# First layer's attention: two phases of eight heads per batch instead of four of four, three score banks, and a ring of three one-bank second-pass buffers

### What does this kernel compute?

```python
q = _heads(query, Wq, bq); k = _heads(key, Wk, bk); v = _heads(value, Wv, bv)
scale = 1.0 / jnp.sqrt(jnp.float32(D))
scores = jnp.einsum('bhsd,bhtd->bhst', q, k) * scale
scores = jnp.where(mask == 0, jnp.float32(-1000000000000.0), scores)
probs = jax.nn.softmax(scores, axis=-1)
ctx = jnp.einsum('bhst,bhtd->bhsd', probs, v)
ctx = ctx.transpose(0, 2, 1, 3).reshape(query.shape[0], -1, E)
return ctx @ Wp.T + bp
```

### What was edited?

A batch is worked in two phases of eight heads instead of four of four. The first pass has three banks (`ps_s`) instead of two and issues one score at a time between second-pass steps. The second pass works on two heads and one bank of 512 columns per step, in a ring of three (`ps_p`), where a step had four heads and two banks, in a ring of two. The second pass and the values run two heads at a time. The first three scores of the next batch are issued in the last three steps of a batch. The next batch's keys are projected and split earlier; SP stores the parts before it loads the queries, and it loads both after POOL has cleared the second quad of the first phase. The maximum is raised twice per batch, for 16 columns each time.

```diff
-STEPS0 = KT + 1
-PER0 = QUADS * STEPS0
-LATER = ((2, 3, 4), (5, 6), (7,), ())
+PAIRS0 = 4 * KT
+PHASE0 = PAIRS0 + 4
+PER0 = 2 * PHASE0
+TILES0 = 2 * HQ
...
-        ps_s = [a.ps(f"ps_s{i}", [P, W]) for i in range(2)]
-        ps_p = [a.ps(f"ps_p{i}", [P, 2, W]) for i in range(2)]
+        ps_s = [a.ps(f"ps_s{i}", [P, W]) for i in range(3)]
+        ps_p = [a.ps(f"ps_p{i}", [P, 2, S]) for i in range(3)]
...
 # SP, window
+                sp.wait_ge(sem["k_split"], ONE + done + 1)
+                sp.wait_ge(sem["k_stacked"], ONE + done * STACK)
+                sp.dma_start(k_parts.rearrange("c p k -> p c k"), parts[:, 0, :, :]).then_inc(sem["k_stored"], 16)
-                sp.wait_ge(sem["m_zeroed"], ONE + done * QUADS + 1)
+                sp.wait_ge(sem["m_zeroed"], ONE + done * QUADS + 2)
                 for g, group in enumerate(Q_GROUPS):
...
-                sp.wait_ge(sem["k_split"], ONE + done + 1)
-                sp.wait_ge(sem["k_stacked"], ONE + done * STACK)
-                sp.dma_start(k_parts.rearrange("c p k -> p c k"), parts[:, 0, :, :]).then_inc(sem["k_stored"], 16)
                 sp.wait_ge(sem["k_stored"], ONE + (done + 1) * 16)
...
 # POOL, window
-                clear_max(done, LAST, 1 - half, 0)
+                clear_max(done, 2, 1 - half, 0)
+                split_keys(done + 1)
+                clear_max(done, 3, 1 - half, 1)
...
-                clear_max(done, 0, half, 1)
-                split_keys(done + 1)
-                clear_max(done, 1, half, 2)
-                clear_max(done, 2, half, 3)
+                clear_max(done, 0, half, 2)
+                clear_max(done, 1, half, 3)
...
 # PE
-            def values(quad, half, k, after):
+            def values(quad, half, k, pair, after):
                 pe.wait_ge(sem["p_act"], after)
-                for i in range(4):
+                for i in (2 * pair, 2 * pair + 1):
...
+                for f in range(2):
+                    mask = maskT[:, wi] if f else mask_kept
+                    side = half if f else 1 - half
+                    for i in range(PAIRS0):
+                        g, k, pair = i // (2 * KT), i // 2 % KT, i % 2
+                        if i == 0:
+                            one_score(done, half, f * TILES0 + 3)
+                        if i < 12:
+                            one_score(done, half, f * TILES0 + i + 4)
+                        elif i > 12 and f == 0:
+                            one_score(done, half, TILES0 + i - 13)
+                        elif i > 12:
+                            first_scores(done + 1, 1 - half, i - 13)
+                        shifted_scores(done, mask, (2 + 2 * f) % QUADS + g, side, k, pair, at_shifted(f, i))
...
+                        if i == 1:
+                            turn_max(done, done * 2 + f, f, (6 + 4 * f) % 8)
+                        if i == 3:
+                            turn_max(done, done * 2 + f, f, (7 + 4 * f) % 8)
+                        if i == PAIRS0 - 2:
+                            turn_max(done, done * 2 + f + 1, f, 4 * f)
+                            turn_max(done, done * 2 + f + 1, f, 4 * f + 1)
...
 # DVE, window
-                for f in range(QUADS):
-                    for j in range(HQ):
-                        reduce_one(wi, f, j)
-                    raise_max(done, f, b)
...
+                for i in range(TILES0):
+                    reduce_one(wi, i)
+                    if i == 13:
+                        merge(at, 0, done * 2 + 1)
+                raise_max(done, 0, b)
+                for i in range(TILES0):
+                    reduce_one(wi, TILES0 + i)
+                    if i == 12:
+                        merge(at, 1, done * 2 + 2)
+                        with dve.If(finish != 0):
+                            give_heads(at, dve.snap(n_given))
+                raise_max(done, 1, b)
+                with dve.If(finish != 0):
+                    add_to_x(b, dve.snap(n_given))
```

More of the change, by code:

```diff
@@ L404, in l0_attention @@
         v = a.sb("v", [P, 2, KT, H0, DV])
-        masked = a.sb("masked", [P, 2, W], BF16)
+        masked = a.sb("masked", [P, 3, W], BF16)
         probsT = [a.sb("probsT", [P, KT, 4, S])[:], spare.rearrange("p (k i r) e -> p k i (r e)", k=KT, i=4)]
@@ L432, in l0_attention @@
         CHUNKS = NT * P // W
-        LAST = QUADS - 1
         def windows(eng):
@@ L456, in l0_attention, with at_shifted, at_turn, free_slot @@
         Q_STACK = len(Q_GROUPS) * 16
[L458 to L462, removed]
+        def at_shifted(f, i):
+            return f * PHASE0 + i + (i >= 2) + (i >= 4) + 2 * (i == PAIRS0 - 1)
+        def at_turn(f, pair):
+            return f * PHASE0 + (at_shifted(0, 1) + 1, at_shifted(0, 3) + 1, at_shifted(0, PAIRS0 - 2) + 1,
+                                 at_shifted(0, PAIRS0 - 2) + 2)[(pair + 2) % 4]
+        def free_slot(step):
+            return max(step - 2, 0)
         @block.sync
@@ L497, in _ @@
             each_window(sp, live, last, n, window)
-            sp.wait_ge(sem["ctxT_ps"], ONE + sp.snap(n))
+            end = sp.snap(n)
+            sp.wait_ge(sem["k_stacked"], ONE + sp.snap(end * STACK))
+            sp.wait_ge(sem["q_stacked"], ONE + sp.snap(end * Q_STACK))
+            sp.sem_inc(sem["k_stacked"], STACK)
+            sp.sem_inc(sem["q_stacked"], Q_STACK)
+            sp.wait_ge(sem["ctxT_ps"], ONE + end)
             sp.dma_start(ctx_sb[:], ctx_rows[START[-1]:START[-1] + W, :].rearrange(
@@ L540, in clear_max @@
                 none = zeros[SHIFTED, :].unsqueeze(1).broadcast_to([PARTS0, 4, S])
-                pool.wait_ge(sem["p_ps"], ONE + done * PER0 + at_shifted(quad, KT - 1) + 1)
+                pool.wait_ge(sem["p_ps"], ONE + done * PER0 + at_shifted(nth // 2, KT * 2 * (nth % 2 + 1) - 1) + 1)
                 pool.tensor_tensor(q_st[SHIFTED, half, 4 * quad:4 * quad + 4, :], none, none,
@@ L574, in _ @@
             pe.wait_ge(sem["q_sb"], ONE + CHUNKS)
-            pe.wait_ge(sem["state_ready"], ONE + 1)
+            pe.wait_ge(sem["state_ready"], ONE + 2)
             pe.wait_ge(sem["rows_set"], ONE + 7)
@@ L592, in project_values @@
                 mm.then_inc(sem["v_ps"], 1)
[L594 to L601, removed]
-                          start=True, stop=True).then_inc(sem["s_ps"], 1)
@@ L604, in turn_max @@
[L604 to L609, removed]
-                for j in range(HQ):
-                    i, t = j % 4, j // 4
-                    mm = pe.matmul(slot[:, i, t * P:(t + 1) * P], neg_m[:, quad * HQ + j, :], ident_bf[:], start=True,
-                                   stop=True, tile_position=(0, ROWS0))
-                mm.then_inc(sem["p_ps"], 1)
@@ L616, in shifted_scores, with one_score @@
[L616 to L626, removed]
+            def one_score(done, half, i):
+                h, t = i // HQ * 4 + i % 4, i % HQ // 4
+                free = i - 2 if i > 2 else (-1, 0, 0)[i]
+                pe.wait_ge(sem["s_sb"], ONE + done * 2 * TILES0 + free)
+                pe.matmul(ps_s[i % 3][:], q_st[:, half, h, t * P:(t + 1) * P], k_st[:, half, h, :],
+                          start=True, stop=True).then_inc(sem["s_ps"], 1)
@@ new lines, in first_scores, with turn_max @@
+            def first_scores(done, half, i):
+                if i == 0:
+                    pe.wait_ge(sem["k_stacked"], ONE + (done + 1) * STACK)
+                    pe.wait_ge(sem["q_stacked"], ONE + (done + 1) * Q_STACK)
+                    pe.wait_ge(sem["m_zeroed"], ONE + done * QUADS + 2)
+                one_score(done, half, i)
+            def turn_max(done, ready, f, pair):
+                step = at_turn(f, pair % 4)
+                pe.wait_ge(sem["m_ready"], ONE + ready)
+                pe.wait_ge(sem["p_act"], ONE + done * PER0 + free_slot(step))
+                for c in range(2):
+                    for t in range(QT):
+                        column = pair // 2 * HQ + t * 4 + pair % 2 * 2 + c
+                        mm = pe.matmul(ps_p[step % 3][SHIFTED, c, t * P:(t + 1) * P], neg_m[:, column, :], ident_bf[:],
+                                       start=True, stop=True, tile_position=(0, ROWS0))
+                mm.then_inc(sem["p_ps"], 1)
@@ new lines, in shifted_scores @@
+            def shifted_scores(done, mask, quad, half, k, pair, step):
+                pe.wait_ge(sem["p_act"], ONE + done * PER0 + free_slot(step))
+                bank = ps_p[step % 3]
+                pe.matmul(bank[:], ident_bf[:], mask[:, k, :].unsqueeze(1).broadcast_to([P, 2, S]), start=True,
+                          stop=False)
+                for c in range(2):
+                    h = 4 * quad + 2 * pair + c
+                    mm = pe.matmul(bank[:, c, :], k_st[:, half, h, k * P:(k + 1) * P], q_st[:, half, h, :],
+                                   start=False, stop=(c == 1))
@@ L636, in values @@
                                    tile_position=(0, 32 * i))
-                if k == KT - 1:
+                if k == KT - 1 and pair == 1:
```

(167 more changed lines are left out.)

### What does the profiler show before the change?

The page is one execution under the profiler, slowest core; times in us unless marked ns, Lnnn a source line. Parts: engine busy times, 40 slices in busy tenths (PEclk is TensorE's granted clock), DMA queues, the critical chain, the costliest instruction groups (busy, mean ns, idle before and its releaser), DMA issues. The chain is left out here.

```text
span 2694.6 us, 40091 instructions
## 1 busy us (share of the span) xinstructions
PE 1818.4 (67%) x10908; PEld 1102.2 (41%) x10909; DVE 1148.4 (43%) x3835; ACT 877.8 (33%) x1400; POOL 423.1 (16%) x298
## 2 busy tenths in 40 slices
PE   2247888888888882699999953435666666337771
PEld 1023333333333331477777733425444544224440
DVE  3725555555555652333333324454334334352221
ACT  3024444444444441144444422323323323112110
POOL 1622223222222320000000002333000000004004
PEclk8568899899889995599999986766778878659885
DMA  2123222322322212000000032200100010411112
GB/s 61 48 49 52 42 42 44 50 36 42 52 42 42 46 15 74 0 1 0 0 0 0 0 125 79 93 16 3 34 21 19 20 37 20 153 37 38 39 41 69
DMA packets 89571, 106.56 MB, mean 40 GB/s; under 512 B 12116, under 2 KB 71670, under 8 KB 87286
## 3 DMA queue, kind: packets, MB, share of 16 engines
q1 hardware_dynamic: 82678, 91.14, 14.8%
q10 hardware_dynamic: 4608, 8.39, 0.8%
q0 software_dynamic: 2048, 4.20, 0.6%
HBM read 70.15 MB, written 33.55 MB: 38 GB/s over the span
## 5 line engine op out<-in xcount | busy, mean ns | idle before, releaser
L874 DVE CUSTOM_DVE_ANT_0 masked<-ps_s,mask_bf 128x512 bf16<-128x512 f32 x512 | 339.2, 690 | 321.6 <-PE ps_s L601 309.8
L601 PE MATMUL ps_s<-k_st,q_st 128*128 128x512 bf16 x512 | 193.4, 426 | 148.8 <-DVE m_win L874 89.6
L1160 DVE SCALAR_TENSOR_TENSOR x_sb<-e_ps_y,weight,x_sb 128x128 f32 x512 | 144.2, 344 | 310.9 <-PE e_ps_y L1112 310.9
L1112 PEld LDWEIGHTS e_ps_y<-w,e_hid 128*128 128x128 f32 x2048 | 247.5, 192 | 57.4 <-issue 30.6
L1145 ACT ACTIVATE e_hid<-e_ps_h,b 128x512 f32<-128x512 f32 x256 | 174.8, 687 | 242.9 <-PE e_ps_h L1099 238.4
L1112 PE MATMUL e_ps_y<-w,e_hid 128*128 128x128 f32 x2048 | 248.0, 275 | 0.0
L542 POOL TENSOR_TENSOR q_st<-a_zeros 3x1024 bf16<-3x1024 f32 x64 | 120.7, 1887 | 640.8 <-PE ps_p L625 640.8
L625 PE MATMUL ps_p<-q_st,k_st 128*128 128x256 bf16 x1040 | 213.6, 290 | 0.0
L1099 PE MATMUL e_ps_h<-xlnT,w 128*128 x448 | 210.8, 593 | 0.0
L796 ACT ACTIVATE xln<-ps_p 128x1024 f32<-128x1024 f32 x132 | 135.2, 1024 | 206.7 <-PE ps_p L625 205.9
L796 ACT ACTIVATE probsT<-ps_p 128x1024 f32<-128x1024 f32 x128 | 131.1, 1024 | 187.8 <-PE ps_p L625 187.0
(11 more groups left out here) (328 smaller groups left out, 2908.0 us busy)
## 6 DMA issues: line engine op xcount, KB each, us to landing
k_st<-k_parts SPq DMA_DIRECT2D x128, 128.0 KB
q_st<-q_parts SPq DMA_DIRECT2D x32, 192.0 KB
k_parts<-parts SPq DMA_DIRECT2D x16, 384.0 KB, 2.5
ctx_sb<-in_ctx SPq DMA_DIRECT2D x17, 256.0 KB, 15.7
sorted_x<-zeros SPq DMA_DIRECT2D x8, 512.0 KB, 5.1
sorted_y<-zeros SPq DMA_DIRECT2D x8, 512.0 KB, 5.1
c_rows<-in_ctx SPq DMA_DIRECT2D x16, 256.0 KB, 2.9
v_scratch<-c_v_out ACTq DMA_DIRECT2D x16, 256.0 KB, 2.1
```

Source lines behind the costliest of these rows:

```text
L601: pe.matmul(ps_s[j % 2][:], q_st[:, half, h, t * P:(t + 1) * P], k_st[:, half, h, :], start=True, stop=True).then_inc(sem["s_ps"], 1)
L874: dve.tensor_tensor_reduce(masked[:, j % 2, :], ps_s[j % 2][:], mask_bf[:, j // 4, wi, :], 1.0, NO_MAX, ALU.add, ALU.max, m_win[:, c:c + 1 ...
L1112: mm = pe.matmul(ps_y[e % 2][:, t, :], hid[:, e % 2, half, t * P:(t + 1) * P], w2[:, e, half, :], start=(half == 0), stop=(half == 1))
L1160: dve.scalar_tensor_tensor(x_t, ps_y[e % 2][:, t, :], w_t, x_t, ALU.mult, ALU.add).then_inc(y_added, 1)
```

### What were the times without the change?

| | |
|---|---|
| time, median of 3 runs (lowest, highest) | 2697.98 us (2694.13, 2699.0) |
| profiled execution: its time, its span | 2696.35 us, 2694.6 us |
| busy over the span: PE, weight load, DVE, ACT, POOL | 1818.4, 1102.2, 1148.4, 877.8, 423.1 us |
| 600 to 868 us (five batches of this attention): PE, DVE, ACT, POOL | 221.66, 152.41, 120.92, 65.46 us |
| granted PE clock in that stretch | 0.91 of full speed |

### What did the forecast say?

A loop through the key transfer bounds attention: clear to keys falls from 28.8 to 22.6 us, first score to clear grows from 24.6 to about 32, so 18 us more over 16 batches: 2715 us, range 2655 to 2765.

### Did it help?

Run time went up by 2.4%.

The kernel after took 2766.2 us (median of 4 runs, 2753.13 to 2767.77) beside 2698.49 us of the kernel before (4 runs): 1.0244 times as long, 95% interval 1.0211 to 1.0277. The profiled spans are 2694.6 and 2765.0 us, 70.4 us apart.

A forecast was written before the change was run, and what follows sets the result against it.

The forecast's parts named there:

- the 18 us forecast for the attention: Attention's 16 batches: the loop becomes 54.6 us, 1.1 us more per batch, 18 us more in all.
- the transfer is in the loop: Attention: a batch's period is a loop through the key transfer; keys land 18.9 us after their first issue.
- moving split and store out of the loop gains 6.2 us per batch: Second quad's clear to the keys' landing: 22.6 instead of 28.8 us, as split and store end before that clear.
- three steps, two turns of maxima and a head projection: First score to clear: this work now comes first, as the first score stands three steps earlier; about 4.9 us more.
- the values, two heads at a time, cost about 3.5 us more per phase: Values: four ran in 0.55 us, two need some 0.45, and bf16/f32 changes double; about 3.5 us more a phase.
- the period was 53.5 us before and would be 54.6 us: Attention batch, clear to clear: 53.5 us before, 54.6 us after, 1.1 us more.
- start and drain are equal: Before and after the loop of batches: start and drain taken as equal, so no change in time.
- The strongest way to the other side: Two heads' values take half of four's time, PE keeps its clock: loop some 49 us, about 2625 us; faster 0.33.
- VectorE's waits between first score and clear shrink by perhaps 1 us: First score to clear: VectorE's waits shrink by perhaps 1 us, although first reductions now wait for the addition to x.

### Why was the prediction right in kind and too low in size?

The main cause of the 2.4%: a batch's period is a loop through the next batch's key transfer, and two parts of the change put more PE work into that loop than a third part took out. First score to the clear that releases the transfer went from 23.6 to 31.7 us, clear to the next first score from 28.6 to 23.7 us; that leaves 3.2 us per batch, and the mean period went from 52.2 to 55.3 us. With the first scores put back behind the batch's end, and nothing else, the kernel was 0.9% faster than the one before; with the values put back to four heads at a time, and nothing else, 0.6% slower; with both put back, 3.7% faster. After itself is 2.4% slower.

The runs split the 8.1 us by which first score to clear grew. It was 23.6 us before and 21.6 us with both parts put back (-2.0); with the early scores in place and the values four heads at a time it was 28.0 us, so the early scores add 6.4 us; with both parts in place it was 31.7 us, so the values two heads at a time add 3.7 us.

The forecast was 2715 us (2655 to 2765), 17 us more than before. The 2766.2 us measured are 68 us more, four times that, and 1.2 us above the upper end. So the direction followed from the mechanism, and the size did not. Of the 55 us between the 18 us forecast for the attention and its 73 us, 21 are a gain that was put too high (clear to keys), 11 a cost that was put too low (first score to clear), 8 the two ends of the loop of batches, and 15 the start and the drain, which were put at nothing without a reason.

- **That the transfer is in the loop** was right. With half of the key transfers left out the period fell from 55.3 to 49.9 us.
- **That moving split and store out of the loop gains 6.2 us per batch** was right in kind: 4.9 us came. The term was mis-sized at the transfer: from first issue to first score the keys took 20.2 instead of 18.5 us, where I had kept 18.9 us. They now follow the queries on the queue within 1.3 us (662.48 and 663.80 us), where the queries were issued 19 us ahead before (605.54 and 624.40 us). From first issue to landing they took 19.3 to 19.8 us in the mean in the four kernels with the new order and the whole transfer, and 17.5 and 18.2 us in the two with the old order; the order was not changed alone, so the queries in front are the likely cause and not a shown one. The Trainium skill, "DMA: Bandwidth & Descriptors", section "Queues, rings and completion order", states that each DMA engine consumes the descriptors of a ring in order; these 1.7 us agree with that.
- **That three steps, two turns of maxima and a head projection now stand between first score and clear, for 4.9 us,** was right as a mechanism and too small: 6.4 us, as above. PE ran this rest of the old batch at a low clock, a granted 0.58 in the 6.9 us behind one key wait, and waited behind it for VectorE, 1.20 us in the batch shown: VectorE reduces the new scores only after the old batch's addition to x, which this rest must first feed, so 7.3 us passed there from the first score to its reduction. With the three scores put back, the key wait vanished, the period fell by 6.5 us, the granted clock rose from 0.94 to 1.00, and PE's own 48.35 us per batch became the bound. What the clock alone is worth was not measured.
- **That the values, two heads at a time, cost about 3.5 us more per phase** was near: 3.9 us per batch by undoing it, 3.6 us by doing it alone in the kernel before. In that nearness is some luck. The price of one block was too low: two heads take 0.54 us, not the 0.45 us that I had assumed, and four take 0.55. Part of it was hidden: with the values put back to four heads PE stood idle for VectorE 0.7 us longer between first score and clear (2.4 against 1.7 us), and with the values two heads at a time in the kernel before the key transfer was 0.7 us shorter. The Trainium skill, "TensorEngine Tiling (Array Packing)", section "Tiling Modes", states that different tiles can execute matmuls in parallel; the trace agrees, and shows that two empty column tiles give nothing back.
- **That the period was 53.5 us before and would be 54.6 us** failed on the base. The 53.5 us were read from one pair of batches; the mean is 52.2. The forecast of the loop after was near its mean of 55.3, so the difference, 1.1 us, should have been about 2.4 us from the right base, and was 3.1 us.
- **That start and drain are equal** was wrong, and cost 15.4 us: the drain runs twice the heads through the second pass (25.6 against 13.2 us), and the first key transfer waits behind the queries (+3.0 us). The code showed both.
- **The strongest way to the other side**, 2625 us, rested on two heads taking half the time of four, and on PE keeping its clock. Neither held: 0.54 against 0.55 us, and a clock of 0.58 behind the wait for keys.
- **That VectorE's waits between first score and clear shrink by perhaps 1 us** did not come in the kernel after: PE stood idle there for VectorE 1.9 us per batch before and 1.7 us after. With both parts put back all of PE's idle time there was 0.7 us, so that gain was in the rest of the change, and the early scores took it away again.

The sum closes for the kernel with both parts put back: its period is 7.1 us shorter than before (52.2 to 45.1), over 16 batches 113 us, less 11 us of start and drain (+3.7 and +7.4 us), which is 102 us. Its attention ends at 916.96 instead of 1019.21 us, and its time is 2686.57 - 2587.59 = 99 us shorter. For the kernel after, the 57.8 us of the batches are a remainder and not a check; the mean period accounts for 50 of them. Which of the three score banks, the ring and the two longer phases shortens first score to clear by 2.0 us was not tried.

### What carries over to other kernels?

When the next item's data is fetched into a buffer that the current item must first release, add up the whole loop: first use, work up to the release, transfer. Moving the first use ahead of the rest of the old item puts that rest into the loop; it helps only where the data is there early enough. Where operations run side by side in parts of the array, count how many are issued together: splitting a group of four into two of two here took twice 0.54 us instead of once 0.55 us. And take the base of such a sum from the mean over all rounds, not from one.

### What did the runs show of the hardware that was not expected?

- A PE matmul of f32, 9 columns wide and 256 long, costs the same for two heads side by side as for four: 0.54 and 0.55 us from its start to the next operation.
- Behind a key wait of 5.35 us PE ran at a granted 0.58 for 6.9 us; in the kernel before it was 0.57 over the 7.8 us behind a wait of 2.59 us. With the first scores put back there was no such wait, the clock stayed at 1.00, and the period fell by 6.5 us, where 4.5 us had been estimated for the moved work at full clock.
- The batch in which the loop of eight unrolled batches turns, one of the 16, took 61.2 us after instead of about 55, and 52.7 instead of 48.35 with the first scores put back. In the kernel before (53.7 us, another batch took 54.4) and with both parts put back (45.7 in a mean of 45.1) it does not stand out. VectorE's timeline after (612 to 645 us) has the gap under "issue", a time in which it waited for nothing that the profile shows:

```profile
635.14 0.69 DVE L913 CUSTOM_DVE_ANT_0 masked<-ps_s,mask_bf 128x512 bf16<-128x512 f32 x1 [3.25 <-issue]
```

  What fills it was not tried.
